# Attention in one block, the last head read back by chunk, and experts' weights broadcast by DMA

**Profiler page.** One profiled execution on the slowest core, in us unless ns is written; L12 is line 12 of the kernel. 1 busy time (PEld: TensorE's weight loads), 2 busy tenths in 40 slices (PEclk: granted clock), 3 DMA queues, 4 the chain that ended last, 5 costly groups with the idle time before them and its releaser, 6 DMA issues. The chain is left out here.

```text
span 2155.1 us, 46430 instructions
## 1 busy us (share of the span) xinstructions
PE 1835.6 (85%) x18052; PEld 894.3 (41%) x18052; DVE 1638.0 (76%) x3581; ACT 1122.3 (52%) x2079; POOL 516.6 (24%) x432
## 2 busy tenths in 40 slices
PE   6777788999599999996899977777848999999957
PEld 2222264334155555552434322222523555555434
DVE  5899965556589999992655559999658999989645
ACT  5544323222267778885312264443432887778825
POOL 2798920000100000000100029988220000000012
PEclk9899999999689999998899989999876999999968
DMA  5433300000302222211000005433021222322110
GB/s 171 113 129 117 112 1 1 0 1 0 104 23 48 48 52 51 54 28 28 1 0 0 0 13 136 127 110 95 1 68 48 47 50 54 55 52 50 27 14 20
DMA packets 50934, 110.51 MB, mean 51 GB/s; under 512 B 14621, under 2 KB 18122, under 8 KB 49178
## 3 DMA queue, kind: packets, MB, share of 16 engines
q1 hardware_dynamic: 50426, 107.02, 20.1%
q10 hardware_dynamic: 288, 0.52, 0.1%
HBM read 89.02 MB, written 17.30 MB: 49 GB/s over the span
## 5 line engine op out<-in xcount | busy, mean ns | idle before, releaser
L1783 ACT ACTIVATE a1hd_probs<-a1hd_ps_k 128x512 f32<-128x512 f32 (+3 forms) x640 | 302.2, 542 | 118.3 <-PE a1hd_ps_k L1681 81.0
L1783 ACT ACTIVATE a0hd_probs<-a0hd_ps_k 128x512 f32<-128x512 f32 (+3 forms) x640 | 302.0, 541 | 117.0 <-PE a0hd_ps_k L1681 79.0
L1663 PE MATMUL a0hd_ps_q<-a0hd_k_op,a0hd_q_op 72*32 72x512 bf16 (+3 forms) x2560 | 269.2, 368 | 28.6 <-DMA a0hd_k_op<-a_k_parts 18.9
L1663 PE MATMUL a1hd_ps_q<-a1hd_k_op,a1hd_q_op 84*32 84x512 bf16 (+3 forms) x2560 | 268.6, 367 | 28.2 <-DMA a1hd_k_op<-in_alibi_k 19.0
L1741 DVE TENSOR_REDUCE a1hd_maxes<-a1hd_ps_q 128x1 f32<-128x512 f32 x384 | 252.1, 686 | 24.8 <-PE a1hd_ps_q L1663 21.5
L1741 DVE TENSOR_REDUCE a0hd_maxes<-a0hd_ps_q 128x1 f32<-128x512 f32 x384 | 252.3, 686 | 24.3 <-PE a0hd_ps_q L1663 20.9
L1677 PE MATMUL a0hd_ps_k<-a0hd_q_op,a0hd_k_op 75*32 75x512 bf16 (+3 forms) x2560 | 260.8, 352 | 6.8 <-ACT a0hd_probs L1783 4.5
L1677 PE MATMUL a1hd_ps_k<-a1hd_q_op,a1hd_k_op 87*32 87x512 bf16 (+3 forms) x2560 | 260.7, 351 | 6.7 <-ACT a1hd_probs L1783 3.9
L995 ACT ACTIVATE e_silu<-e_psg,all_me_b 128x512 f32<-128x512 f32 x128 | 87.8, 687 | 253.7 <-PE e_psg L917 253.6
L1101 DVE SCALAR_TENSOR_TENSOR e_mid<-e_psv,all_me_b,e_silu 128x512 f32<-128x512 f32 x128 | 95.8, 750 | 94.9 <-PE e_psv L919 90.8
L1699 PE MATMUL a1hd_ps_o<-a1hd_probs,a1hd_vh 128*32 128x512 f32 (+3 forms) x1376 | 159.1, 505 | 0.9 <-ACT a1hd_probs L1783 0.5
(11 more groups left out here) (307 smaller groups left out, 3243.6 us busy)
## 6 DMA issues: line engine op xcount, KB each, us to landing
m0sc_c_rows<-m_bc_rows SPq DMA_DIRECT2D x32, 512.0 KB, 3.6
m1sc_c_rows<-m_bc_rows SPq DMA_DIRECT2D x32, 512.0 KB, 4.0
m0sc_b_rows<-m_bc_rows SPq DMA_DIRECT2D x32, 256.0 KB, 4.2
a_oT<-a_outputs SPq DMA_DIRECT2D x32, 256.0 KB
m1sc_b_rows<-m_bc_rows SPq DMA_DIRECT2D x32, 256.0 KB, 4.5
a0hd_q_op<-a_q_parts SPq DMA_DIRECT2D x16, 288.0 KB
a0hd_k_op<-a_k_parts SPq DMA_DIRECT2D x16, 288.0 KB
a_outputs<-a0hd_o_sb SPq DMA_DIRECT2D x256, 18.0 KB
```

The source lines that it names most:

```text
L1663: last = pe.matmul(ps_q[32 * r:32 * r + 32, bank, 0:width], q_op[k % SLOT][0:NR, part(t, r)], k_op[k % SLOT][0:NR, kc * CH:kc * CH + width ...
L1783: act.activation(probs[:, n % PSLOT, 0:width], ps_k[:, n % KB, 0:width], ACT.Exp).then_inc(exp_done, 1)
```

**Starting point.**

- time, median of 3 runs: 2159.43 us (2159.21 to 2161.2)
- profiled execution: 2157.18 us, span 2155.1 us
- granted TensorE clock, mean: 0.934
- PE / PEld busy: 1835.6 us (85%) / 894.3 us (41%)
- DVE busy: 1638.0 us (76%)
- ACT / POOL busy: 1122.3 us (52%) / 516.6 us (24%)
- DMA: 110.51 MB, 51 GB/s on average

**Reference program.**

```python
def _moe(x, Wg, W1, b1, W2, b2, W3, b3):             # E = 8 experts, K = 2, twice in the program
    topv, topi = jax.lax.top_k(xt @ Wg.T, K)
    comb = einsum('tke,tk->te', one_hot(topi, E), softmax(topv))
    h = silu(einsum('th,efh->etf', xt, W1) + b1) * (einsum('th,efh->etf', xt, W2) + b2)
    eo = einsum('etf,ehf->eth', h, W3) + b3
    return einsum('eth,te->th', eo, comb)

def _attention(x, Wq, Wk, Wv, Wo):                   # 16 heads of 8, causal, twice (once with ALiBi)
    attn = softmax(where(causal, -inf, q @ k.T * scale + bias))
    return (attn @ v) @ Wo
```

**Patch.** In the experts' stage the weights are turned by TensorE in f32, stored to DRAM by SyncE and loaded back as rows broadcast to 128 partitions, four slots ahead; VectorE multiplies from SBUF instead of PSUM. The selection matmuls and the splits into bf16 parts of the weights and of b3 are gone; b3 is added by one f32 matmul. The three blocks of attention become one block. Parts of q and k have two chunk buffers and are stored per chunk, and head 0's operands are loaded per chunk. The maxima are split by GpSimd, and turned by two matmuls instead of one transpose, one item earlier in the stream. The last head's output is read back per chunk, and the division, Wo and the addition run per chunk; those of the first two chunks stand among the last head's matmuls on TensorE. The cut diff:

```diff
-        comb3_T = m.sb("comb3_T", [SPL * NE, TOK], BF16)
-        b3_rest = m.sb("b3_rest", [SPL * NE, P])
-        b3_parts = m.sb("b3_parts", [SPL * NE, SPL, P], BF16)
+        comb_T = m.sb("comb_T", [NE, TOK])
+        w_rows = m.sb("w_rows", [P, WR, CH])
...
             def add_b3(c):
-                for s in range(SPL):
-                    pe.matmul(pso[:, :], b3_parts[:, s, :], comb3_T[:, tokens(c)], start=False, stop=False,
-                              skip_group_check=True)
+                pe.matmul(pso[:, :], w["b3"][:, :], comb_T[:, tokens(c)], start=False, stop=False,
+                          skip_group_check=True)
...
-            def weight(c, e):
-                pe.matmul(psc[:, e % 2, :], g["sel_e"][:, e, :], comb3_T[:, tokens(c)], start=True,
-                          stop=True).then_inc(c_ready, 1)
+            def turn_weights(c):
+                if c >= 2:
+                    pe.wait_ge(comb_copied, c - 1)
+                for j in range(TPC):
+                    last = pe.transpose(psp[:, c % 2, tile(j)], is0[:, TPC * c + j, :], g["ident"][:, :])
+                last.then_inc(comb_turned, 1)
...
+                if k in (11, 13):
+                    if k == 11:
+                        pe.wait_ge(weights_ready, 1)
+                    for c in range(k - 11, k - 9):
+                        turn_weights(c)
...
+                if k in (11, 13):
+                    for c in range(k - 11, k - 9):
+                        act.wait_ge(comb_turned, c + 1)
+                        act.activation(comb_T[:, chunk(c)], psp[:, c % 2, :], ACT.Copy).then_inc(comb_copied, 1)
...
             def make_hid(c, k, slot):
                 e = k // NEF
                 dve.wait_ge(v_free, c * K + (k + SL + 1))
-                dve.wait_ge(c_ready, c * NE + (e + 1))
+                n = c * NE + e
+                dve.wait_ge(row_loaded[n % WR], 16 * (n // WR + 1))
                 dve.wait_ge(hid_free, c * K + (k + 1))
-                dve.tensor_tensor(hid[:, k % SL, :], mid[:, slot, :], psc[:, e % 2, :], ALU.mult).then_inc(hid_made, 1)
+                dve.tensor_tensor(hid[:, k % SL, :], mid[:, slot, :], w_rows[:, n % WR, :], ALU.mult).then_inc(hid_made, 1)
...
+        @block.sync
+        def _(sp):
+            for c in range(NC):
+                sp.wait_ge(comb_copied, c + 1)
+                sp.dma_start(comb_dram[:, chunk(c)], comb_T[:, chunk(c)]).then_inc(comb_stored[c], 16)
+            for c in range(NC):
+                sp.wait_ge(comb_stored[c], 16)
+                for e in range(NE):
+                    n = c * NE + e
+                    if n >= WR:
+                        sp.wait_ge(hid_made, NEF * (n - WR + 1) + 1)
+                    sp.dma_start(w_rows[:, n % WR, :], comb_dram[e:e + 1, chunk(c)].broadcast_to([P, CH])).then_inc(row_loaded[n % WR], 16)
...
 def attention(nc, g, w, tag, dram, x, xn, alibi):
-            attention_project(nc, g, w, tag + "pr", x, xn, xT, v, q_dram, k_dram, alibi)
-        attention_heads(nc, g, tag + "hd", dram, q_dram, k_dram, v, o_dram, oT, sums, alibi)
-        attention_out(nc, g, w, tag + "ou", x, xn, oT, sums)
...
+            rest = [me.sb(n + "_rest", [P, 2, CH]) for n in ("q", "k")]
+            parts = [me.sb(n, [P, SPL, 2, CH], BF16) for n in ("q_parts", "k_parts")]
...
+            acc = Memory(nc, early, tag + "pr").ps("acc", [P, SPL, CH])
...
+            def project(c):
+                pe.wait_ge(norm.copied, c + 1)
+                for o, wt in enumerate((w["wq"], w["wk"])):
+                    if c:
+                        pe.wait_ge(left[o], c)
+                    pe.matmul(acc[:, o, :], wt[:, :], xT[:, chunk(c)], start=True, stop=True).then_inc(projected, 1)
+                if c:
+                    pe.wait_ge(v_copied, c)
+                for j in range(TPC):
+                    last = pe.matmul(acc[:, 2, tile(j)], xT[:, tile(TPC * c + j)], w["wv"][:, :], start=True, stop=True)
+                last.then_inc(projected, 1)
...
+            def turn(h):
+                use = turn_use[h]
+                pe.wait_ge(max_ready, h + 1)
+                bank_free(use)
+                for r in range(2):
+                    last = pe.matmul(ps_q[32 * r:32 * r + 32, use % QB, 0:P], max_parts[:, r, :], g["ident_b"][:, :],
+                                     start=True, stop=True, skip_group_check=True)
+                last.then_inc(q_ready, 1)
...
+                if h == 0 and n in q_begins:
+                    pe.wait_ge(head0_loaded[q_begins.index(n)], 32)
...
             def spread(c):
-                if c >= 2:
-                    pe.wait_ge(normed, c - 1)
+                pe.wait_ge(inverted, c + 1)
+                if c:
+                    pe.wait_ge(normed, c)
                 for b in range(BPC):
-                    last = pe.matmul(ps_s[:, c % 2, b * (TOK // SB):(b + 1) * (TOK // SB)], g["sel_head"][:, BPC * c + b, :],
-                                     inv[:, :], start=True, stop=True)
+                    last = pe.matmul(ps_s[:, b * BT:(b + 1) * BT], g["sel_head"][:, BPC * c + b, :], inv[:, :],
+                                     start=True, stop=True)
                 last.then_inc(spread_ready, 1)
-            pe.wait_ge(inverted, 1)
-            spread(0)
-            for c in range(NC):
-                if c + 1 < NC:
-                    spread(c + 1)
+            def output(c):
                 pe.wait_ge(normed, c + 1)
                 if c >= 2:
                     pe.wait_ge(added, c - 1)
                     last = pe.matmul(ps_y[:, c % 2, tile(j)], total[:, c % 2, tile(j)], w["wo"][:, :], start=True, stop=True)
                 last.then_inc(y_ready, 1)
...
+                    if h == LAST and n == 20:
+                        pe.wait_ge(q_read, USES)
+                        spread(0)
+                    if h == LAST and n == 24:
+                        output(0)
+                    if h == LAST and n == 28:
+                        spread(1)
+                    if h == LAST and n == 32:
+                        output(1)
+            for c in range(2, NC):
+                spread(c)
+                output(c)
...
+                    if c >= 2:
+                        act.wait_ge(stored[c - 2], 64)
+                    act.activation(parts[o][:, 0, c % 2, :], acc[:, o, :], ACT.Copy, scale=scale[o]).then_inc(first_part[o], 1)
...
+            def invert(c):
+                rows = slice(BPC * HEADS * c, BPC * HEADS * (c + 1))
+                dve.wait_ge(last_back[c], 32)
+                dve.tensor_tensor(pair[rows, :, :], sums[rows, 0:2, :], sums[rows, 2:4, :], ALU.add).then_inc(paired, 1)
+                dve.wait_ge(paired, c + 1)
+                dve.tensor_tensor(inv[rows, :], pair[rows, 0, :], pair[rows, 1, :], ALU.add).then_inc(summed, 1)
+                dve.wait_ge(summed, c + 1)
+                dve.reciprocal(inv[rows, :], inv[rows, :]).then_inc(inverted, 1)
...
+            stream(turn, item, 0, POSITIONS)
+            dve.wait_ge(k_ready, NK * LAST)
+            dve.memset(inv[:, :], 0.0).then_inc(cleared, 1)
+            dve.wait_ge(cleared, 1)
+            dve.wait_ge(o_back, 16 * 2 * LAST)
+            for c in range(NC):
+                invert(c)
                 add_partials(c)
+                divide(c)
+                if c:
+                    ahead.normalise(dve, c - 1)
+                add(c)
+                if c + 1 < NC:
+                    dve.wait_ge(added, c + 1)
+                    ahead.stats(dve, c)
...
+            def split_maxima(h):
+                def part(s):
+                    return max_parts[:, :, :].rearrange("p r n -> p (r n)")[:, s * NT:(s + 1) * NT]
+                pool.wait_ge(neg_ready, h + 1)
+                pool.tensor_copy(part(0), neg_max[:, :]).then_inc(chain, 1)
+                pool.wait_ge(chain, 3 * h + 1)
+                pool.tensor_tensor(part(1), neg_max[:, :], part(0), ALU.subtract).then_inc(chain, 1)
+                pool.tensor_tensor(max_rest[:, :], neg_max[:, :], part(0), ALU.subtract).then_inc(chain, 1)
+                pool.wait_ge(chain, 3 * h + 3)
+                pool.tensor_tensor(part(2), max_rest[:, :], part(1), ALU.subtract).then_inc(max_ready, 1)
...
+            pool.wait_ge(k_ready, NK * LAST)
+            pool.wait_ge(o_back, 16 * 2 * LAST)
+            for c in range(NC):
+                pool.wait_ge(last_back[c], 32)
                 if c >= 2:
-                    ahead.normalise(dve, c - 2)
-            add(NC - 1)
-            ahead.normalise(dve, NC - 2)
+                    pool.wait_ge(total_ready, c - 1)
+                pool.tensor_tensor(upper[:, c % 2, :], oT[:, 2, chunk(c)], oT[:, 3, chunk(c)], ALU.add).then_inc(upper_ready, 1)
+                ahead.power(pool, c)
...
+            def store_parts(c):
+                for s, ready in enumerate((first_part, second_part, third_part)):
+                    sp.wait_ge(ready[0], c + 1)
```

(162 more changed lines are left out.)

651 lines of the change are left out of this document (186 added, 465 removed).

**Outcome.** Faster: a run takes 3.7% less time than it did.

The changed kernel takes 2080.87 us (median of 4 runs, 2077.3 to 2083.09) against 2159.32 us before: a ratio of 0.9634, 95% interval 0.9618 to 0.9651, some 78 us. The forecast was 2080, so the total was met, but its four terms did not come out so: the attentions' ends brought 40 us less than forecast, and the middle, the experts and the starts brought 24, 8 and 5 us more.

What follows compares the result with a forecast made beforehand. It took TensorE to bound the experts and each attention's middle, and waits to bound each attention's two ends. Gains of 15 + 16 + 44 + 4 = 79 us from 2159 gave 2080 us, 8 times in 10 between 2055 and 2108.

Steps and rivals of the forecast that it cites:

- the attentions' ends: End of each attention: three of four chunks move under the last head, leaving some 14 of about 36 us; 22 us, twice: 44.
- the middle: Middle of each attention: moving the split of the maxima to GpSimd brings perhaps 2 us, twice: 4.
- the experts: Experts' stage: 64 selection matmuls leave TensorE, 20.5 us, less costs of the biases' matmul and first chunks' waits; 15 us.
- the starts: Start of each attention: loading head 0 per chunk saves 8 of 19 us, twice: 16, though storing by chunk lengthens the projection.
- The price of one: Experts: each of the 64 weights' matmuls holds TensorE for 0.32 us, from its start to the next expert's product.
- 2 were forecast: Experts: the first chunk of each stage waits perhaps 2 us for rows loaded only after all four chunks' stores are issued.
- 1 us in all was forecast: Experts: the biases' single f32 matmul in place of three bf16 ones costs about 1 us in all.
- TensorE's idle time before the maxima's matmuls: Middle: TensorE idles only 7.3 us for VectorE in a whole attention, so moving the split brings perhaps 2 us each.
- three of the four chunks move under the last head; what is left is one chunk's work: End of each attention: only one store, one read back and one chunk's work remain, some 14 us of about 36.

**Why the time was right and two of its terms were not.**

The main cause of the 78 us is three gains, in the middle of the attentions (28.5 us), in the experts (23.4) and at the attentions' starts (21.0); the largest gain that was forecast, at the attentions' ends, came to 4.0 us. That the sum of the four terms, 79 us, came within 2 us of the 77 that the span lost was luck: 40 us too much in one term stood against 38 us too little in the other three.

**Experts: forecast 15, measured 23.4 us in the trace, some 20 us by undoing it (with the experts' stage of before put back into the changed kernel it took 2103.3 us).** The mechanism was right: TensorE had no gap, and the 64 selection matmuls came off it. The price of one was too small. It was read as the 0.32 us from its start to the next matmul's; with the 0.10 us that the f32 matmuls lose on either side of it, it is 0.51 us, 5.66 against 5.15 us for an expert. Read a price as the difference of two periods, not as the length of the part. Of the 64 x 0.51 = 32.6 us, 4.6 are given back while TensorE waits for the hidden rows whose weights are the first to come by DMA (2.3 us a stage; 2 were forecast), and some 2.4 by the biases' f32 matmul (1.05 us to the next start against 0.75 for the three bf16 ones, eight times; 1 us in all was forecast). The other 2 us or so were not placed.

**Starts: forecast 16, measured 21.0 us.** Loading head 0 by chunk lets the maxima begin 17.7 us earlier, and 6.1 us of that are lost again in the first attention (there VectorE waits 5.8 us for the last chunk's parts, whose buffer must be stored first, and 2.3 us where a chunk's load is late); in the second it is 17.4 and 8.0. This is read from the traces; no run tested it.

**Middle: forecast 4, measured 28.5 us.** The forecast took TensorE's idle time before the maxima's matmuls (7.3 us an attention waiting for VectorE) as the most that VectorE's relief could bring. That step failed. TensorE was shown busy for 194.3 of 200 us and yet started 5.0% more matmuls when the waits went. The Trainium skill says in "Trainium Kernel Development and Optimization", section "Performance Expectations", that matmul busy time is a bad metric for the distance to the limit, since matmuls are pipelined; the 194.3 against 198.1 us for 3732 and 3918 matmuls agree with it. The sign that could have been read is VectorE: on the old path, its five small instructions for the split stand in a row between the maxima of two heads (722.0 to 723.0 us in the trace before), once in each of 16 heads of both attentions, some 33 us in all.

The split was only half of it. Put back on VectorE it cost the changed kernel 22 us; moved alone in the kernel before it brought 7, and only 1.8 in the middles. The other half is the order of the three PSUM banks, the buffers between TensorE and VectorE in the maxima's pass: before, each head began anew at bank 0 and so reused two banks one turn early. Undone alone in the changed kernel it cost 19 us; together with the split, in the kernel before, the two brought 24 us (2135.0 against 2158.9). Two waits stand behind one another at the border of two heads: with the split alone moved, VectorE's waits for TensorE grew from 25.2 to 39.3 us in the first middle, and with the banks run on as well they were 29.4. The banks' order alone was not tried in the kernel before. The forecast left the banks out.

**Ends: forecast 44, measured 4.0 us (33.5 won in the tails, 29.5 lost in the last heads).** The step that failed is "three of the four chunks move under the last head; what is left is one chunk's work". Only two were through when the last head ended, and they were not free: the last head grew from 29 to 44 us, since the sums of chunk 0 arrive 14 us after VectorE is ready for them and TensorE stands before the matmuls placed among the last head's (960 to 970 us: 5.68 of 10 us busy, mean granted clock 0.66). And the work by chunk is longer. From the first addition of sums to the last addition to x took 22.0 us for all four chunks before (1016.7 to 1038.7); one by one they take 41.6 (960.3 to 1001.9 us), 8 to 13 each. Some 8 us of the difference are the inverse, now made four times at 2.9 to 3.8 us on 32 partitions instead of once at 4.9 us on 128. Another 10.5 us are VectorE's waits for TensorE, 11.2 us against 0.7, because each chunk's two waits stand in its own chain instead of under another chunk's additions. TensorE, much of that time without work, was also slower there: at a granted clock of 0.50 (the 1.2 GHz level, 990 to 1000 us) the four spread matmuls of a chunk took 2.08 us, where such a group before took 1.03 at a granted clock of 1.00 (1026.9 us). With the matmuls of the first two chunks put behind the last head the kernel took 2076.5 us, and the ends were 2.4 us shorter, so the overlap on TensorE brings nothing.

What stays open: 3 to 4 us an attention of the middle, which neither the split nor the banks explain (the maxima are also turned one item earlier; not tried alone), and the start, which was read from the traces only.

**What to carry to other kernels.**

Cost a part that shares a busy engine by the period with it and without it, and do not bound what relief can bring by the idle time shown for TensorE, whose matmuls overlap (194.3 us of 200 shown busy here left room for 5.0% more of them). When a loop's buffers begin anew at each outer step, look at how many uses lie between the last of one step and the first of the next: a ring that runs on may be worth as much as the work that one takes away. Work moved under another stage must have its inputs there in time, and cutting it by chunk pays only if its fixed costs are not paid again for each chunk.

**What the runs showed of the hardware that was not expected.**

- F32 matmuls lose 0.10 us on either side of a bf16 one of 24 rows: 1.82 against 1.72 us ahead of it, 0.96 against 0.86 behind it. An f32 one of 8 rows costs its f32 neighbours the same (0.95 against 0.86 ahead of it), so it is not the type alone.
- A VectorE reciprocal of 32 partitions by 256 took 1.74 us, of 128 by 256 1.75 us: fewer partitions saved no time.
- The same VectorE addition of 32 by 256 took 1.37 us at 961.0, while GpSimd added two SBUF tensors of 128 by 512 (960.4 to 962.1), and 0.41 us at 973.7. The Trainium skill's "SBUF — State Buffer", section "SBUF: two separate sides", says that VectorE instructions with two SBUF inputs and GpSimd ones that read SBUF take a shared pair of ports for a whole instruction each. The first duration agrees; the second does not show it, since GpSimd is recorded in a small instruction of 128 by 4 then (973.0 to 974.5; spans of GpSimd are rough). What separates the two was not tested.
